# Pauses between GpSimd's indirect transfers in a two-layer expert network

## The diff under test

Behind chunk 0, layer 0's scatters wait at every fourth transfer until all sent so far have landed, and layer 1's wait at each. Layer 0's gathers wait between groups of four, layer 1's at each transfer, in all chunks but the last. The steps at which VectorE combines are moved later and further apart, in both layers; layer 0's are kept in order (`latest`).

```diff
--- before.py
+++ after.py
@@ -50,6 +50,7 @@
 WCOLS = 2 * D + D
 AT_DOWN = 2 * D
 RING = 3
+PACE = 4
 
 
 def most_blocks(tokens, top_k, experts):
@@ -580,8 +581,12 @@
 
             def scatter(c):
                 pool.wait_ge(routed, c + 1)
+                sent = 0
                 for n in range(*chunks[c]):
                     for k in range(top_k):
+                        if c > 0 and sent > 0 and sent % PACE == 0:
+                            pool.wait_ge(scattered[c], 16 * sent)
+                        sent += 1
                         pool.indirect_dma_start(out=d["rows0"][c][0:rooms[c] * P],
                                                 out_offset=bass.IndirectOffsetOnAxis(ap=row_of[:, n, k:k + 1], axis=0),
                                                 in_=own_rows(n), in_offset=None, bounds_check=rooms[c] * P - 1,
@@ -598,6 +603,8 @@
                         continue
                     if g >= RING:
                         pool.wait_ge(combined, g - RING + 1)
+                    if c < len(chunks) - 1 and first > chunks[c][0]:
+                        pool.wait_ge(gathered[(g - 1) % RING], 16 * 2 * top_k * ((g - 1) // RING + 1))
                     for n in range(2):
                         for k in range(top_k):
                             pool.indirect_dma_start(out=yg[g % RING][:, n * top_k + k, :], out_offset=None,
@@ -804,9 +811,10 @@
                     hold(dve, combined, g + 1)
                     row_statistics(dve, core, st, stats, first // CH, first + 2 - CH, CH)
 
-            combined_at = {}
+            combined_at, latest = {}, 0
             for g, (c, first) in enumerate(groups):
-                combined_at.setdefault(plan.chunk_end[c] + combine_step(c, (first - chunks[c][0]) // 2), []).append(g)
+                latest = max(latest, plan.chunk_end[c] + combine_step(c, (first - chunks[c][0]) // 2))
+                combined_at.setdefault(latest, []).append(g)
 
             def finish(g):
                 combine(g)
@@ -1075,7 +1083,7 @@
 
         combine_at = {}
         for g, (c, first) in enumerate(groups):
-            combine_at[g] = flow.chunk_end[c] + 7 + math.ceil(2.3 * ((first - chunks[c][0]) // 2 + 1))
+            combine_at[g] = flow.chunk_end[c] + 7 + math.ceil(4.6 * ((first - chunks[c][0]) // 2 + 1))
 
         block = ctx.enter_context(nc.Block())
 
@@ -1137,8 +1145,12 @@
 
             def scatter(c):
                 pool.wait_ge(routed, c + 1)
+                sent = 0
                 for n in range(*chunks[c]):
                     for k in range(GROUP_K):
+                        if c > 0 and sent > 0:
+                            pool.wait_ge(scattered[c], 16 * sent)
+                        sent += 1
                         pool.indirect_dma_start(out=d["rows"][c][0:rooms[c] * P],
                                                 out_offset=bass.IndirectOffsetOnAxis(ap=row_of[:, n, k:k + 1], axis=0),
                                                 in_=own_rows(n), in_offset=None, bounds_check=rooms[c] * P - 1,
@@ -1155,8 +1167,14 @@
                         continue
                     if g >= RING:
                         pool.wait_ge(combined, g - RING + 1)
+                    got = 2 * GROUP_K * (g // RING)
                     for n in range(2):
                         for k in range(GROUP_K):
+                            if c < len(chunks) - 1:
+                                if n + k > 0:
+                                    pool.wait_ge(gathered[g % RING], 16 * (got + GROUP_K * n + k))
+                                elif first > chunks[c][0]:
+                                    pool.wait_ge(gathered[(g - 1) % RING], 16 * 2 * GROUP_K * ((g - 1) // RING + 1))
                             pool.indirect_dma_start(out=yg[g % RING][:, k, n, :], out_offset=None,
                                                     in_=d["results"][c][0:rooms[c] * P],
                                                     in_offset=bass.IndirectOffsetOnAxis(ap=row_of[:, first + n, k:k + 1], axis=0),
@@ -2499,7 +2517,7 @@
 
 def combine0(c, entry):
 
-    wait, apart = ((9, 1.9), (6, 1.9), (99, 1))[c]
+    wait, apart = ((11, 2.4), (7, 2.4), (99, 1))[c]
     return wait + math.ceil(apart * (entry + 1))
 
 
```

## The computation

```python
# layer 0: 7 experts, 2 per row, and a shared one
probs = sigmoid(xt @ w_r + b_r + routing_bias)
top_p, top_i = top_k(probs, 2); top_p = top_p / sum(top_p)
out = shared(xt) + sum_e comb[:, e] * (silu(xt @ wg[e]) * (xt @ wu[e])) @ wd[e]
# layer 1: 16 experts in 4 groups; the best 2 groups of a row, 4 experts within them
masked = where(gmask, scores + bias, -1e9); topk_idx = top_k(masked, 4)
out = sum_e combine[:, e] * (silu(xf @ w_gate[e].T) * (xf @ w_up[e].T)) @ w_down[e].T
```

## Baseline

| | |
|---|---|
| median of 3 runs | 1800.53 us (1795.66 to 1802.89) |
| the profiled execution, its own time | 1794.31 us |
| its span | 1792.5 us |
| PE busy | 1548.3 us, 86% |
| DVE busy | 1057.4 us, 59% |
| ACT busy | 749.3 us, 42% |
| POOL busy | 506.9 us, 28% |
| scatters of layer 1 (L1142) | 64, 55.6 us for the 56 of one group |
| gathers of layer 1 (L1160) | 64, 66.0 us |

### One profiled run, no edit

One profiled execution on the slowest core, in us unless ns is written; L12 is line 12 of the kernel. 1 busy time (PEld: TensorE's weight loads), 2 busy tenths in 40 slices (PEclk: granted clock), 3 DMA queues, 4 the chain that ended last, 5 costly groups with the idle time before them and its releaser, 6 DMA issues. The chain is left out here.

```text
span 1792.5 us, 40591 instructions
## 1 busy us (share of the span) xinstructions
PE 1548.3 (86%) x15079; PEld 1372.3 (77%) x15110; DVE 1057.4 (59%) x2352; ACT 749.3 (42%) x1301; POOL 506.9 (28%) x437
## 2 busy tenths in 40 slices
PE   7979999999999978598826888888579999999994
PEld 5868878888888777598724666766479989999994
DVE  5746556547446557456755777777546466447452
ACT  4424344344344422254414766666123343343331
POOL 4044311211110025335662333233133232024031
PEclk9999999999999988799967998998569999999997
DMA  6215612421420042356730000000723223223222
GB/s 254 106 57 191 215 63 95 141 90 63 143 91 32 1 157 78 115 164 208 214 115 5 2 1 2 0 0 2 284 79 98 88 85 106 78 78 124 78 91 71
DMA packets 105913, 173.22 MB, mean 97 GB/s; under 512 B 11168, under 2 KB 78880, under 8 KB 104864
## 3 DMA queue, kind: packets, MB, share of 16 engines
q1 hardware_dynamic: 89296, 130.04, 21.8%
q0 software_dynamic: 14016, 40.39, 7.0%
q10 hardware_dynamic: 2448, 0.61, 0.2%
HBM read 87.51 MB, written 83.49 MB: 95 GB/s over the span
## 5 line engine op out<-in xcount | busy, mean ns | idle before, releaser
L116 PE MATMUL e_p_gu<-e_w_hi,e_xt_hi 128*128 (+1 forms) x868 | 255.3, 294 | 8.5 <-DVE e_xt_lo L679 6.3
L116 PE MATMUL e_p_gu<-e_w_lo,e_xt_hi 128*128 (+1 forms) x868 | 249.3, 287 | 0.0
L116 PE MATMUL e_p_gu<-e_w_hi,e_xt_lo 128*128 (+1 forms) x868 | 249.3, 287 | 0.0
L1260 DVE SCALAR_TENSOR_TENSOR e_gated<-e_gated,e_share,e_p_gu 128x128 f32<-128x128 f32 x320 | 96.9, 344 | 173.0 <-ACT e_gated L1184 168.7
L116 PEld LDWEIGHTS e_p_gu<-e_w_hi,e_xt_hi 128*128 128x128 f32 x868 | 169.8, 196 | 9.9 <-issue 7.5
L116 PEld LDWEIGHTS e_p_gu<-e_w_lo,e_xt_hi 128*128 128x128 f32 x868 | 170.2, 196 | 0.0
L116 PEld LDWEIGHTS e_p_gu<-e_w_hi,e_xt_lo 128*128 128x128 f32 x868 | 170.1, 196 | 0.0
L1184 ACT ACTIVATE e_gated<-e_p_gu 128x256 f32<-128x256 f32 x160 | 61.2, 383 | 234.8 <-PE e_p_gu L116 234.7
L116 PE MATMUL e_p_y<-e_w_hi,e_hid_hi 128*128 (+1 forms) x434 | 142.8, 329 | 1.1 <-DVE e_hid_lo L696 0.8
L1160 POOL DMA_INDIRECT e_xn<-results,e_row_of x64 | 66.0, 1031 | 227.5 <-issue 180.0
L116 PE MATMUL e_p_y<-e_w_lo,e_hid_hi 128*128 (+1 forms) x434 | 123.7, 285 | 0.0
(11 more groups left out here) (329 smaller groups left out, 4356.9 us busy)
## 6 DMA issues: line engine op xcount, KB each, us to landing
results<-e_y SPq DMA_DIRECT2D x81, 256.0 KB, 2.2
e_moved<-rows SPq DMA_DIRECT2D x40, 272.0 KB, 2.9
pa_x<-in_x SPq DMA_DIRECT2D x7, 1536.0 KB, 6.6
e_moved<-rows SPq DMA_DIRECT2D x41, 256.0 KB, 3.6
w_qk_in<-in_we SPq DMA_DIRECT2D x24, 384.0 KB, 6.2
we_parts<-w_qk_in SPq DMA_DIRECT2D x24, 384.0 KB, 2.3
we_parts<-a_e_lo SPq DMA_DIRECT2D x24, 384.0 KB, 2.4
rows<-a_zero SPq DMA_DIRECT2D x8, 1088.0 KB, 5.8
```

The costliest lines, as they stand in the source:

```text
L116: mm = eng.matmul(out, lhs[a], rhs[b], start=start and n == 0, stop=stop and n == len(terms) - 1, skip_group_check=skip)
L1260: last = dve.scalar_tensor_tensor(gated[h % 2][:, b, :], gated[h % 2][:, b, :], share[x % 2][:, b, j:j + 1], up[:, b, :], ALU.mult, ALU.mult)
```

## On the chip

Run time went up by 4.7%.

The kernel with the change takes 1884.33 us (median of 9 runs, 1879.81 to 1891.93), the kernel before beside it 1800.75 us (10 runs). The ratio is 1.0472, with a 95% interval of 1.0446 to 1.0497: 84 us slower, outside the range given.

The account below looks back on a forecast made before the run. In layer 1 TensorE was taken to set the pace, waiting for chunk loads; layer 0 ends in gathers with TensorE idle. 1800.5 + 18 + 3 + 15 = 1836.5, a little off for shorter waits: 1834 us, range 1815 to 1850.

Parts of the forecast that it names:

- Direction: Whole kernel: slower by over 0.5%, chance 0.84; within 0.5% 0.08, faster by over 0.5% 0.08.
- All three places it named: Layer 1's chunk 1 load 18 us late, chunk 3's scatters about 3 us late, layer 0's ending gathers about 15 us later.
- the tail of layer 1: End of layer 1: it has no pauses and keeps its length.
- Chunk 2's scatters in layer 1: Layer 1: these scatters were said to have room, so no time was added for them.
- The slack of chunk 1's first load: Layer 1: load issued at 1405.50, needed at 1425.73; with some 3 us for the load, about 17 us to spare.
- the price of a waited scatter: Layer 1: landing 2.5 us plus an estimated 0.4 us to notice it, 2.9 us in place of 1.29.
- gathers, put at 3.1 us: Layer 1: the 24 gathers ahead of chunk 3's scatters now take some 3.1 us each.
- the term of 18 us: Layer 1, chunk 1: paced scatters make the first load late, landing at about 1444; TensorE stalls some 18 us.
- 3 us predicted: Layer 1: chunk 3's scatters, behind 24 paced gathers, arrive about 3 us late.
- 15 us predicted: Layer 0's end: later combine steps free the ring later, so chunk 2's 16 unpaced gathers end near 950, about 15 us later.
- Chunk 2's scatters, said to "have room": Layer 0: the scatters' pauses, 7.5 us at most, have room and add nothing.
- The way to the other side: Back-to-back transfers slow loads, stores or VectorE today; pauses and later combines give that back, with more landing slack: 1790 us.

## Looking back

### Why the prediction was wrong

**The main cause.** The change made the kernel 84 us slower (1884.33 against 1800.75 us) because waits between GpSimd's transfers put three of its moves onto the path that sets the end. In layer 1 the 24 scatters of chunk 1 took 3.56 us each in place of 1.29, and TensorE stood still 33.3 us for the chunk's first load: with these waits alone the kernel took 1835.45 us, 37 us more than before. In layer 0 GpSimd's own transfers and pauses became one chain to the end of the phase: its pauses alone cost 29 us (1827.40 us). Chunk 3's scatters in layer 1 came behind 24 paced gathers and were paced themselves: 25.7 us in that stretch, of which taking out the eight scatters' own waits gave back 17.2 us, or 19 us of the kernel's time (1865.72 us). The later combine steps alone, with no pause, cost 5 us (1803.38 against 1798.03 us).

**Direction: right.** The prediction said slower, by 34 us, because a chunk's loads wait for all its scatters and layer 0 ends in a row of gathers. All three places it named are the three in which the trace has the loss, and the tail of layer 1, which it said would keep its length, did (19.8 and 19.9 us). Chunk 2's scatters in layer 1, said to have room, had it.

**The slack of chunk 1's first load, said to be 17 us: right.** The load was issued at 1405.50 and its rows were turned at 1425.73; with the 3.0 us from issue to turn that the trace after shows (1490.85 to 1493.86) the slack is 17.2 us. Counted from the first scatter, the last one started 52.4 us later than before, and the load went out 50.6 us later (84.4 us in place of 33.9). Less 17.2 this makes 33.4 us, and TensorE waited 33.3; the stretch grew by 34.5. With a wait at every fourth scatter of this chunk alone the last one was only 11.7 us later, and the kernel lost nothing (1796.76 against 1799.59 us).

**The step that failed first: the price of a waited scatter, 2.9 us.** It was put together from a landing of 2.5 us and an estimate of 0.4 us to notice it. The trace shows 3.2 us at best and 3.56 us on average, as six of the 23 steps took 3.7 to 5.2 us; gathers, put at 3.1 us, took 3.95. It was read off a median landing. Of the 0.66 us by which it was short, 0.3 us lie between the 2.9 and the shortest step, because the restart after a landing took 0.7 to 0.8 us and not 0.4; the rest are the late landings, which a chain of waits pays each time. The slack had been spent already, so the error counted in full: 23 x 0.66 = 15.2 us on top of the 18 makes 33.2, and TensorE waited 33.3 us; the term of 18 us measured 34.5 as a stretch. The Trainium skill, "DMA: Bandwidth & Descriptors", section "Anatomy of one DMA — SWDGE (gpsimd) path", gives about 2.0 us fixed and bytes over 436 GB/s for one such transfer; for 128 rows of 1088 bytes that is an estimate of 2.3 us, and the trace agrees for the landing (2.4 us at the least), while the step from one waited transfer to the next was 3.2 us or more.

**The same error where two moves stand in line: 3 us predicted, 25.7 measured.** The prediction let chunk 3's eight scatters follow 24 gathers of some 3.1 us each, and its load come 3 us late. At 3.1 us the scatters would start 74.4 us after the first gather; they started after 92.2, 17.8 later, and their seven steps at 3.5 in place of 2.9 add some 4 more. With the 3 us predicted that makes 25, and TensorE turned the chunk's first rows 24.5 us later than before, counted from the first gather (122.3 in place of 97.8 us), so the mis-sized price is enough to account for the stretch. Where chunk 3's scatters are not paced, a second way, which was missed, is the larger: VectorE reaches a combine before its gathers have landed, and its program is in order, so TensorE waits for it. With the gathers' pauses and the later steps of layer 1 alone, the kernel took 1812.75 us, 15 more than before; TensorE waited 7.1 us there for VectorE (1.1 before) and 3.5 us for the load.

**Layer 0: 15 us predicted, 26.8 measured, and by another mechanism.** The prediction made the later combine steps the cause: chunk 1's third group of gathers was to wait for a ring buffer until about 904, with some 1.5 us for each of the three pauses behind it. With the later steps alone that group did wait for a combine and started at 901.70, and the kernel took 1803.38 us against 1798.03, with a layer 0 of 7.2 us more. In the change it started at 915.27, and not because of a combine, for which GpSimd waited only 0.6 us in all: its own chain had come no further. Two things had lengthened that chain. Chunk 2's scatters, said to "have room", took 28.5 us to the first gather in place of 20.7, and the first gather starts right behind the last scatter in both kernels. (Chunk 1's scatters had room: GpSimd still stood idle for 26.7 us behind them.) And each of the ten pauses between groups of four gathers, not three, added 2.9 us (8.2 us for a group in place of 5.3), not 1.5. Together that is 7.8 + 29 = 37 us; some 10 us went into idle time that GpSimd had between its gathers before, and 27 were left, with 26.8 measured. The pauses alone, with the old steps, gave 1827.40 us. No run had the pauses between scatters, or those between gathers, by themselves; the shares are read from the traces.

**The way to the other side did not come in.** Nothing was won by keeping transfers apart: in layer 1 the stretches in which the pauses kept within the slack were as long as before (first gather of chunk 0 to that of chunk 1: 157.9 before, 158.1 after; chunk 2 to chunk 3: 60.1 and 59.9 us), and with pauses that stayed inside the slack, at every fourth scatter of layer 1's chunk 1 alone, the kernel took 0.9987 (0.9966 to 1.0008) of its time.

### What to carry to other kernels

GpSimd's row of indirect transfers, made to wait for each one, went from its issue interval (1.29 us) to a full round trip (3.6 us on average for scatters, 4.0 for gathers), so count the transfers, multiply by the round trip, and compare with the slack of whatever waits for the last; in these runs a delay below the slack was free, and above it every microsecond was paid. Take the round trip from starts that really waited, and its mean and not the median landing. When an engine's moves stand in one fixed order, carry the delay through to the next moves and to the in-order engines that wait for them.

### What the runs showed of the hardware

- A scatter that waits for the one before never started less than 3.2 us after it, though the landing is shown after 2.4 us at the least and 2.5 in the median: some 0.7 to 0.8 us lie between landing and restart. For gathers of layer 1 the least was 3.5 us in the change and 3.4 us in any run, with landings of 2.7 at the least and 2.8 in the median in the change. Six of the 23 steps took 3.7 to 5.2 us in the change, and six took 3.8 to 4.9 us with the waits of chunk 1 alone (means 3.56 and 3.53 us).
- TensorE's granted clock fell in the stall and came back only after it. Stretches of the kernel after, with busy time of PE, PEld, DVE, ACT and POOL, then the clock, DMA share and GB/s:

```profile
1446.00:1456.00 10.00, 9.75 (x83) 9.54 (x82) 4.43 (x14) 3.51 (x9) 2.94 (x3) 1.00 0.14 49
1456.00:1493.00 37.00, 4.52 (x39) 4.31 (x37) 2.37 (x8) 1.40 (x4) 9.81 (x10) 0.60 0.13 44
1493.00:1500.00 7.00, 6.14 (x38) 6.14 (x39) 2.26 (x7) 2.10 (x5) 0.00 (x0) 0.68 0.74 243
1500.00:1510.00 10.00, 10.00 (x87) 10.00 (x86) 5.23 (x16) 3.78 (x10) 0.00 (x0) 1.00 0.14 39
```

  Busy until 1456, TensorE had the full clock of 2.4 GHz; it worked on until 1460.5 and then stood still until 1493.86. The mean granted over 1456 to 1493 was 0.60, close to the lower level of 1.2 GHz (0.50), and over the 7 us from 1493 it was 0.68. The four transposes behind the stall took 1.12 us, where the same four at full clock took 0.60. The stretch with this stall grew by 34.5 us for a wait of 33.3, and with the waits of chunk 1 alone by 34.1 for a wait of 32.8: a stall here cost little more than 1 us beyond its length.
